# A gather-and-interact recommendation tower: the last block's order, the order within a slot, and the first zeroing products are changed

## The edit

- The indices and the tables' offsets come in one load. The products that set the PSUM banks' state (`bits_ok`) are made of ones, first of all on TensorE, and no longer of centred mixing weights.
- In each slot TensorE makes the channels (`to_channels`) ahead of the mixing, and the pair products stand near the slot's end. The block steps are put at more places between the slot's other steps; VectorE and ScalarE are reordered to match.
- Block 2: its output is turned behind the channels of the last window, its first layer stands behind the last pair products, its second layer behind the output passes of block 3, its third layer behind the turning of block 3's output. The loop has 36 slots in place of 38.
- Block 3: its output passes are made in two column halves of 256 in two banks, the moments and the scaling piece by piece; `keep_clock(1)`, a pair of products that nothing reads, is gone.

```diff
-        o_bank = [tp] * LAST + [ps[:, 2, :]]
-        on_bank = [[fp] * 3] * LAST + [[ps[:, 3, :], ps[:, 3, :], ps[:, 0, :]]]
+        o_bank = [tp] * LAST
+        o_last = [ps[:, 2, 0:MAXD // 2], fp[:, 0:MAXD // 2]]
+        on_bank = [[fp] * 3] * LAST + [[ps[:, 3, :], tp, ps[:, 0, :]]]
         l1_bank = [[tp] * 4] * LAST + [[ps[:, 4, :], ps[:, 4, :], ps[:, 5, :], ps[:, 5, :]]]
-        l2_bank = [[fp] * 2] * LAST + [[ps[:, 2, :], ps[:, 1, :]]]
-        l3_bank = [tp] * LAST + [ps[:, 3, :]]
+        l2_bank = [[fp] * 2] * (LAST - 1) + [[ps[:, 1, :]] * 2, [ps[:, 2, :], ps[:, 1, :]]]
+        l3_bank = [tp] * (LAST - 1) + [ps[:, 1, :], ps[:, 3, :]]
...
+        SLOTS = N + 4
...
+        def block_at(n, d, blocks=LAST):
 
 
             k, r = divmod(n - d - (BW + 3), BW)
-            return k if r == 0 and 0 <= k < LAST else None
+            return k if r == 0 and 0 <= k < blocks else None
...
-            sp.dma_start(ids_sb[:, :], ids).then_inc(ld_ids, 16)
-            sp.dma_start(base_sb[:, :], base).then_inc(ld_ids, 16)
+            sp.dma_start(ids_sb[:, :, :], ids).then_inc(ld_ids, 16)
...
+            def moments_of_last():
+                for h in range(2):
+                    dve.wait_ge(o_done, LAST + 1 + h)
+                    nc.vector.bn_stats(obn[:, h, :], o_last[h]).then_inc(o_bn, 1)
+                dve.wait_ge(o_bn, LAST + 2)
+                nc.vector.bn_aggr(omv[:, :], obn[:, :, :].rearrange("p h s -> p (h s)")).then_inc(o_mv, 1)
+
+            def scale_last():
+                dve.wait_ge(o_sd, LAST + 1)
+                nc.vector.reciprocal(ors[:, :], osd[:, :]).then_inc(o_r, 1)
+                dve.wait_ge(o_r, LAST + 1)
+                for i in range(3):
+                    h, at = divmod(i * BLK, MAXD // 2)
+                    nc.vector.tensor_scalar(on[:, i * BLK:(i + 1) * BLK], o_last[h][:, at:at + BLK], omv[:, 0:1], ors[:, 0:1],
+                                            ALU.subtract, ALU.mult).then_inc(on_ok, 1)
...
-                k = block_at(n, 4)
-                if k is not None:
-                    low_features(k)
                 if 0 <= n - 1 < N:
                     rows_by_gram(n - 1)
+                k = block_at(n, 4)
+                if k is not None:
+                    low_features(k)
                 if 0 <= n - 4 < N:
                     invert_channels(n - 4)
                 if 0 <= n - 1 < N:
@@ -491,37 +506,38 @@
                     scale_rows(n - 1)
                 if 0 <= n - 3 < N:
                     squares_of_channels(n - 3)
+                if n == 1:
+                    pair_coefficients(1)
+                k = block_at(n, 8, LAST - 1)
+                if k is not None:
+                    add_dense(k)
                 k = block_at(n, 0)
                 if k is not None:
                     turn_first(k, 0)
                 k = block_at(n, 1)
                 if k is not None:
                     turn_first(k, 1)
-                k = block_at(n, 2)
+                k = block_at(n, 1)
                 if k is not None:
                     turn_second(k)
                 k = block_at(n, 6)
                 if k is not None:
                     scale_out(k)
-                k = block_at(n, 8)
-                if k is not None:
-                    add_dense(k)
                 if n == 0:
                     pair_coefficients(0)
-                if n == 1:
-                    pair_coefficients(1)
                 if n == 3:
                     clear_turned()
                 if 0 <= n - WLM_SLOT < NQ:
                     low_weights(n - WLM_SLOT)
             turn_first(LAST, 0)
             turn_first(LAST, 1)
+            turn_second(LAST)
+            add_dense(LAST - 1)
             low_of_last(0)
-            turn_second(LAST)
             low_of_last(1)
-            moments_of_out(LAST)
-            scale_out(LAST)
-            dve.wait_ge(z_t, LAST + 2)
+            moments_of_last()
+            scale_last()
...
+                k = block_at(n, 4)
+                if k is not None:
+                    copy_five(k)
                 if 0 <= n - 4 < N:
                     std_of_channels(n - 4)
-                k = block_at(n, 4)
-                if k is not None:
-                    copy_five(k)
-                k = block_at(n, 9)
-                if k is not None:
-                    relu_first(k)
+                if n == N + 3:
+                    for i in range(3):
+                        affine(LAST - 1, i)
+                if 0 <= n - 3 < N:
+                    square_channels(n - 3)
                 if 0 <= n - 2 < N:
                     copy_u(n - 2)
+                k = block_at(n, 6)
+                if k is not None:
+                    std_of_out(k)
+                k = block_at(n, 9, LAST - 1)
+                if k is not None:
+                    relu_first(k)
                 if 0 <= n - 1 < N:
                     std_of_rows(n - 1)
-                k = block_at(n, 6)
-                if k is not None:
-                    std_of_out(k)
-                k = block_at(n, 10)
-                if k is not None:
-                    relu_second(k)
-                if 0 <= n - 3 < N:
-                    square_channels(n - 3)
                 if n < N:
                     copy_turned(n)
-                k = block_at(n, 7)
-                if k is not None:
-                    affine(k)
+                if 0 <= n - 2 < N:
+                    seed(n - 2)
+                k = block_at(n, 9, LAST - 1)
+                if k is not None:
+                    relu_second(k)
                 if 0 <= n - 4 < N:
                     copy_products(n - 4)
+                k = block_at(n, 7, LAST - 1)
+                if k is not None:
+                    affine(k, 0)
+                k = block_at(n, 7, LAST - 1)
+                if k is not None:
+                    affine(k, 1)
+                k = block_at(n, 7, LAST - 1)
+                if k is not None:
+                    affine(k, 2)
                 k = block_at(n, 3)
                 if k is not None:
                     copy_all_features(k)
-                k = block_at(n, 10)
+                k = block_at(n, 10, LAST - 1)
                 if k is not None:
                     copy_y(k)
                 if n == 0:
                     affine_x()
-                if n == 1:
-                    copy_sums()
-                if 0 <= n - 2 < N:
-                    seed(n - 2)
-                if n % NW == NW - 1 and n < N:
-                    put_x(n // NW)
                 for i in range(1, len(HD) // 2):
                     if n == HD[2 * i + 1]:
                         copy_hidden(i)
+                if n == 1:
+                    copy_sums()
+                if n % NW == NW - 1 and n < N:
+                    put_x(n // NW)
                 if 0 <= n - WLM_SLOT < NQ:
                     i = n - WLM_SLOT
                     if i == 0:
@@ -723,8 +747,12 @@
             copy_features(LAST, 0)
             copy_features(LAST, 1)
             copy_five(LAST)
+            relu_first(LAST - 1)
             std_of_out(LAST)
-            affine(LAST)
+            relu_second(LAST - 1)
+            affine(LAST, 0)
+            affine(LAST, 1)
+            copy_y(LAST - 1)
...
+            pe.wait_ge(fill_ok, 1)
+            for bank in range(2, 6):
+                last = nc.tensor.matmul(ps[:, bank, 0:HP], ones_1[:, :], ones_1[:, :].unsqueeze(1).broadcast_to([P, 2, P]),
+                                        start=True, stop=True)
+            last.then_inc(bits_ok, 1)
             pe.wait_ge(ld_const, 16)
             pe.wait_ge(wc_ok, 1)
             nc.tensor.transpose(fp[:, 0:P], wc[:, :], ident).then_inc(p_wce, 1)
             pe.wait_ge(a_wce, 1)
             nc.tensor.matmul(fp[:, P:P + D], wce[:, :], wce[:, 0:D], start=True, stop=True).then_inc(p_gram, 1)
             pe.wait_ge(mix_ok, 1)
-            pe.wait_ge(fill_ok, 2)
             nc.tensor.matmul(tp[:, 0:PROJ], ones_1[0:N_TBL, :], wsic[0:N_TBL, 0, :],
                              start=True, stop=True).then_inc(p_sw, 1)
-
-            for bank in range(2, 6):
-                last = nc.tensor.matmul(ps[:, bank, 0:HP], ones_1[0:N_TBL, :], wsic[0:N_TBL, 0:HALF, :],
-                                        start=True, stop=True)
-            last.then_inc(bits_ok, 1)
...
             def out_five(k):
-                pe.wait_ge(f_ok, 2 * k + (2 if k < LAST else 3))
+                pe.wait_ge(f_ok, 2 * k + 2)
                 if k == 0:
                     pe.wait_ge(a_w5, 1)
                 return nc.tensor.matmul(o_bank[k], zf5[:, :], wl5[:, :], start=False, stop=True)
 
-            def out_products(k, first, end):
-                if first == 0:
+            def out_products(k, part):
+                if part == 0:
                     pe.wait_ge(f_ok, 2 * k + 2)
                     if k == 0:
                         pe.wait_ge(wl_ok, NQ)
-                        pe.wait_ge(wl_lo_ok, NQ)
```

(186 more changed lines are left out.)

11 lines of the change are left out of this document (2 added, 9 removed).

## What the kernel has to compute

```python
e = jnp.stack([tbl_0[ids[:, 0]], ..., tbl_25[ids[:, 25]]], axis=1)   # 512 x 26 x 64

x = layer_norm(dense_t @ Wd.T, gd, bd)                    # 512 x 128
y = layer_norm(jnp.einsum('bnd,ed->bne', sparse_t, Ws), gs, bs)      # 512 x 26 x 128
y = jnp.einsum('bne,pn->bep', y, Wsi)                     # 26 tables mixed into 32 channels
y = layer_norm(y, gsi, bsi)                               # over the 32
y = jnp.swapaxes(y, 1, 2)
T = jnp.concatenate([x[:, None, :], y], axis=1)           # 33 vectors of 128 a sample
Z = jnp.einsum('bnd,bmd->bnm', T, T)
Zflat = Z[:, TRIL_I, TRIL_J]                              # 528 products of pairs
out = layer_norm(Zflat @ Wl.T, gl, bl)                    # 512 wide, the first 384 used
...
h = jnp.concatenate([z, r_dense_t], axis=1)
h = jnp.maximum(h @ W_top1 + b_top1, 0.0)                 # 512
h = jnp.maximum(h @ W_top2 + b_top2, 0.0)                 # 256
y = h @ W_top3                                            # 1
```

## Baseline

| | |
|---|---|
| time, median of 3 runs | 189.24 us (188.28 to 189.46) |
| the profiled execution | 188.94 us, span 187.1 us |
| TensorE busy | 159.2 us (85%) |
| VectorE, ScalarE, GpSimd busy | 115.9, 101.3, 100.3 us |
| granted TensorE clock, mean | 0.964 |
| granted clock, 28 to 152 us / 152 to 157 / 157 to 162 / 162 to 167 | 1.00 / 0.75 / 0.56 / 1.00 |
| granted clock, 167 to 172 us / 172 to 177 / 177 to 188 | 0.62 / 0.70 / 1.00 |
| last gather issued, and its landing | 134.2 us, 2.6 to 3.3 us later |
| TensorE turns the rows of the last window (slot 31) | 142.54 us |
| output products of block 3 end, its output is turned | 176.18 us, 178.42 us |

### Profiler output for the unedited kernel

One profiled execution on the slowest core, in us unless ns is written; L12 is line 12 of the kernel. 1 busy time (PEld: TensorE's weight loads), 2 busy tenths in 40 slices (PEclk: granted clock), 3 DMA queues, 4 the chain that ended last, 5 costly groups with the idle time before them and its releaser, 6 DMA issues.

```text
span 187.1 us, 5244 instructions
## 1 busy us (share of the span) xinstructions
PE 159.2 (85%) x2135; PEld 121.9 (65%) x2135; DVE 115.9 (62%) x312; ACT 101.3 (54%) x290; POOL 100.3 (54%) x108
## 2 busy tenths in 40 slices
PE   0797898988888899997998999889899957759975
PEld 0694566656556676775976677677777646746664
DVE  2708657666788996597488767956785673331221
ACT  3103457777678776578457864765676464121021
POOL 2877777777877777777777777777700000000000
PEclk9999999999999999999999999999999995795799
DMA  6813611164111111111111111111100000000000
GB/s 129 300 22 65 271 26 28 32 164 170 32 30 22 32 28 29 27 28 32 25 31 28 32 25 28 31 29 28 25 11 4 0 5 0 2 4 0 0 0 0
DMA packets 6380, 8.29 MB, mean 44 GB/s; under 512 B 3282, under 2 KB 4051, under 8 KB 6228
## 3 DMA queue, kind: packets, MB, share of 16 engines
q0 software_dynamic: 3328, 3.41, 9.5%
q1 hardware_dynamic: 2740, 4.37, 7.3%
q10 hardware_dynamic: 288, 0.17, 0.4%
HBM read 7.95 MB, written 0.00 MB: 42 GB/s over the span
## 4 chain that ended last, share of the span: by engine, by line
PE 44%; POOL 27%; issue 11%; ACT 9%; DVE 5%; DMA 3%; SPq 0%
POOL emb L277 27%; PE ps L856 7%; PE ps L903 6%; PE ps L795 6%; PE ps L809 4%; PE ps L775 4%; PE ps L826 3%; PE ps L935 3%; PE ps L764 2%; ACT zn L650 2%; PE ps L862 2%; DMA emb<-in_tables,idx 2%; ACT vsq L601 2%; PE ps L917 2%; PE ps L838 1%
## 5 line engine op out<-in xcount | busy, mean ns | idle before, releaser
L277 POOL DMA_INDIRECT emb<-in_tables,idx x104 | 100.1, 963 | 34.6 <-issue 30.8
L795 PE MATMUL ps<-mix,es 128*64 128x192 f32 (+5 forms) x320 | 25.2, 279 | 2.4 <-ACT zs L613 2.1
L795 PEld LDWEIGHTS ps<-mix,es 128*64 128x64 f32 x320 | 20.1, 136 | 6.9 <-issue 3.4
L613 ACT ACTIVATE zs<-ps 128x136 f32<-128x136 f32 x32 | 9.1, 285 | 27.9 <-PE ps L826 27.4
L404 DVE TENSOR_REDUCE ss<-vsq 128x16 f32<-128x512 f32 x32 | 21.8, 681 | 3.1 <-ACT vsq L601 2.8
L809 PE MATMUL ps<-u,wg 64*128 64x128 f32 x256 | 23.0, 298 | 0.3
L414 DVE TENSOR_TENSOR T<-ps,r 128x512 f32<-128x512 f32 x32 | 21.7, 679 | 0.1
L775 PE MATMUL ps<-gram,et 128*128 128x128 f32 (+1 forms) x112 | 19.7, 293 | 2.0 <-ACT et L585 1.9
L775 PEld LDWEIGHTS ps<-gram,et 128*128 128x128 f32 x112 | 15.5, 190 | 8.0 <-issue 4.1
L601 ACT ACTIVATE vsq<-ps 128x512 f32<-128x512 f32 x32 | 18.8, 587 | 2.9 <-PE ps L809 2.3
L560 ACT ACTIVATE ps<-shift 128x512 f32<-128x512 f32 x32 | 19.1, 598 | 0.0
(11 more groups left out here) (120 smaller groups left out, 219.7 us busy)
## 6 DMA issues: line engine op xcount, KB each, us to landing
emb<-in_tables,idx POOLq DMA_INDIRECT x104, 2.4
wl_sb<-in_wlt SPq DMA_DIRECT2D x1, 1280.0 KB, 5.7
w_sb<-in_w SPq DMA_DIRECT2D x2, 512.0 KB, 4.8
w_sb<-in_w SPq DMA_DIRECT2D x1, 768.0 KB
dn<-in_dense_t SPq DMA_DIRECT2D x1, 512.0 KB, 4.2
wsi_sb<-in_wsi_rows SPq DMA_DIRECT2D x1, 208.0 KB, 3.3
hot_sb<-in_hot SPq DMA_DIRECT2D x1, 160.0 KB
wd_sb<-in_wdt SPq DMA_DIRECT2D x1, 128.0 KB, 4.8
```

The costliest lines, as they stand in the source:

```text
L277: nc.gpsimd.indirect_dma_start(emb[:, c % NBUF, t, :], None, tables, bass.IndirectOffsetOnAxis(ap=idx[:, at:at + 1], axis=0),).then_inc(ga ...
L795: last = nc.tensor.matmul(up[D * h:D * h + D, PROJ * s0:PROJ * (s0 + ns)], es[:, c % 2, t, :], mix[:, t, at:at + ns, :].rearrange("p b q - ...
```

## Forecast, written ahead of the run

Gathers were taken to set the pace up to slot 15, TensorE's chain behind it. 189.2 - 1.5 (loop) - 0.3 (start) - 7.5 (drain) - 1 (clock) + 1 (overhang) = 179.9, stated as 180.0 us, range 176.8 to 184.5.

## Timing with the edit

Change in run time: -8.4%.

The changed kernel takes 173.0 us (median of 4, 172.41 to 173.61), the kernel before 189.35 us (median of 4). The ratio is 0.916, with a 95% interval of 0.911 to 0.922: 16.4 us less, where 9.2 us had been forecast. Measured once more beside the kernel before, the changed kernel took 172.88 us, with a ratio of 0.923 (0.913 to 0.932), which is 14.4 us of 187. An execution more than 1.5% above the fastest of its kernel counts as slow, and every ratio, and every gain worked out from one, rests on the others alone; beside the experiments these took 185.5 to 188.6 us for the kernel before, 187 us on average.

What follows compares the result with a forecast made beforehand.

Steps and rivals of the forecast that it cites:

- the loop: Loop behind slot 15, bound by TensorE: only waits can go, 1.5 us off the two largest, which sum to 2.7 us.
- the earlier channels of the drain: Drain: last channel products no longer wait for the turning of block 2's output; scaled channels about 1.3 us earlier.
- the clock: Block 3's output passes, 5.29 us: may come 1 us cheaper if TensorE idles less and keeps its clock.
- the start: Kernel start, gather-bound part: the single load of indices and offsets may save 0.3 us.
- The late layers free the last products and the turning: Drain: block 2's layers no longer hold these back, 6.2 us; with the earlier channels, passes start 7.5 us earlier.
- The overhang of 1 us at the end: End: block 2's second layer (2 us), where TensorE waited 2.4 us, overhangs with the dense part by about 1 us.
- The rival: Slots bound by TensorE: late products add 0.6 us wait in each of 20, 12 us, giving 191.5 us; slower chance 0.03.

## Review

### Why the prediction was right in its direction and wrong in size

The forecast was 180.0 us, with a range from 176.8 to 184.5. Measured were 173.0 us. The waits that it named are the ones that went, but three terms of its sum were too small: the loop, the earlier channels of the drain, and the clock.

**The main cause.** TensorE works its instructions in program order, and the change takes waits out of that order. Over the span TensorE is idle 18.8 us in place of 27.9, and busy 153.0 us in place of 159.2; of these 6.2 us less, 3.0 lie in the first layer and the passes, which the clock shortened, and 1.5 in the loop. No single part carries the gain, which was 16.4 us at first and 14.4 us, by a ratio of 0.923, when measured again. The order of the window steps (channels ahead of mixing, pair products late, ScalarE to match) gave 3.8 us alone in the kernel before (ratio 0.980, 0.966 to 0.993), and mixing first again on both engines cost 5.1 us in the changed kernel. Placing block 2's three top layers behind the last pair products, with VectorE's second turning of block 3 made earlier, gave 4.5 us alone (ratio 0.976, 0.962 to 0.990); putting the layers alone back cost 3.7 us. Both together gave 9.2 us (ratio 0.951). The remaining 5.1 us (178.0 against 172.9 us) lie in the finer division of the block steps, where TensorE's idle time between slots 15 and 31 fell from 6.7 to 3.1 us, and in the start and the end. This last share was found by subtraction.

The Trainium skill, "PSUM — Partial Sum Buffer", section "Engine vs sequencer instructions", says that ScalarE's queue is strictly first in, first out and that matmuls start and complete in program order. The trace agrees: with TensorE's two steps swapped and ScalarE's left, the pair products waited 12.3 us for a copy that stood behind a square, and the kernel took 184.9 us.

**The loop is bound by TensorE behind slot 15: right; only waits can go, and 1.5 us of them: wrong.** The prediction took 1.5 us off the two largest waits (2.7 us) and 0.3 us off the start. The rows of the last window were turned 3.7 us earlier (142.5 to 138.8 us), and nothing of that came from the start, as slot 15's rows were turned at 72.6 and 72.8 us. For the same work from there to slot 31's rows TensorE's idle time fell by 2.4 us (5.3 to 2.9) and its busy time by 1.5 us (64.6 to 63.0). That busy time can fall at a granted clock of 1.00 was not in the forecast. It comes with the order of the window steps, which alone brought it to 63.4 us; why is left unexplained. This term was 1.9 us too small. In truth the loop gained more, as four of block 2's output passes (1.1 us) now stand ahead of that mark.

**Channels forward in the drain: right; 1.3 us: wrong.** From the last rows to the last scaled channels it was 15.5 us and became 12.1. The forecast moved only the channel step from behind the turning of block 2's output. With the window order alone it was 13.4 us, so the order was worth 2.1 us here and not 1.3. The other 1.3 us are mostly the four output passes that moved ahead of the last rows. The term was 2.1 us too small.

**The late layers free the last products and the turning: right.** The forecast took 6.2 us for it, and the passes did come that much closer behind the channels (12.1 to 5.9 us). The last products start 0.06 us after the channels (3.9 us before). Part of the fit is luck: the forecast allowed 3.9 us for the first layer and 1.4 us for the turning, and they took 4.5 and 0.9 us.

**The clock: the way was right, 1 us was wrong.** The passes fell from 6.2 us at a granted clock of 0.59 to 3.9 us at 1.00, so 2.3 us; the 5.29 us in the forecast left out their last pair of products. TensorE had been busy without a break ahead of them, 5.29 us in 5.29, where before it was busy 4.75 us in the 8.20 us ahead. In the kernel before with only the late layers and VectorE's earlier turning, passes at full width took 3.9 us too at a clock of 1.00, so it was the clock and not the two halves. With only the window order changed, TensorE still waited 1.7 us for VectorE's second turning ahead of the passes, and they took 6.2 us at 0.59. The Trainium skill, "TensorE: Matmul & The Clock Gate", section "Part 1: The HAM clock gate (the "warmup" mystery)", says that the clock has two states, 1.2 and 2.4 GHz, and that the low one is the default, which activity lifts. The trace agrees: in the kernel before TensorE was busy 0.11 us in the 1.6 us from 152.0, the clock was 0.74 in the 2.0 us behind, 0.50 in 155.6 to 156.6 us, where no product ran, and 1.00 in the last 10.9 us.

**The overhang of 1 us at the end: too large.** Block 2's second layer now stands where TensorE waited for block 3's moments. From the end of the passes to the end of the span it was 10.9 us and is 11.2.

In sum, three terms were 1.9, 2.1 and 1.3 us too small, and the cost at the end was 0.8 us too large. That is 6.1 us of the 6.9 us between the sum of 179.9 and 173.0; the profiled execution, at 173.6, is closer. Adding the terms and keeping each on its careful side made the error one-sided.

The rival, that products at the slot's end add 0.6 us in each slot, did not come: the products wait 1.6 us in all of the 16 slots. Its 191.5 us also does not follow from the forecast's terms, as 179.9 and 12 make 191.9.

### What to carry to other kernels

When one engine runs a software pipeline in program order, the order of the engine that delivers its data must be moved with it: the same swap made on one engine alone took the kernel from 173.0 us to between 181.4 and 185.6, made on both engines to 178.1. In the drain, put work that nothing waits for (the late layers of an older block) behind the step that the chain waits for: here behind the last pair products, worth 3.7 us when it alone was undone. When several waits are removed, estimate each from the marks of the drain (rows, channels, products, passes), since the listed waits of the loop fell by 2.2 us where the mark moved by 3.7 us. Check that the same work stands ahead of a mark in both kernels.

### What the runs showed of the hardware that was not expected

The kernel before, executed again and again, takes 185.5 to 190.6 us, and the time follows the mean granted clock: 185.5 and 185.8 us at 0.99, 188.2 us at 0.973, 189.2 us at 0.964, 190.6 us at 0.955. The changed kernel spreads over 172.2 to 173.6 us. So the order of the work alone does not fix the clock: one and the same kernel took 5 us longer at 0.955 than at 0.99.

In the drain a first layer of the same 24 products took 2.94 us at a clock of 1.00 in two kernels (late layers put back, only the window order changed), 4.50 us in the changed kernel and 5.19 us in the kernel before, at 0.54. With the late layers put back TensorE had been busy 9.49 us of the 12.04 us ahead of that layer and the clock was 1.00; in the kernel before it had been busy 10.72 us of the 14.09 us ahead, and the clock fell. Both clocks bear on what the late placing seems worth. Undoing it cost 3.7 us, but the layer put back was 1.6 us shorter than in the changed kernel. Trying it alone gave 4.5 us, of which up to 2.3 us lie in passes at the full clock. As the interval of the 4.5 us (about 2 to 7 us) holds the 3.7, it is not shown that the two differ.
